# A graph network and ODE kernel: transposes of x moved to the head of the node unit, and two ScalarE steps moved ahead of the chunk's exponential

## What was changed

In each unit, TensorE's transposes of x tile `n + 4` go ahead of `update1` instead of behind it. On ScalarE, the copy of their high half, and the normalisation of x tile `n + 5`, go ahead of the exponential of chunk `n`; the copy stood behind that exponential, the normalisation behind the fourth step of mish. No instruction is added or removed, and VectorE's and GpSimd's programs are the same.

```diff
--- before.py
+++ after.py
@@ -989,16 +989,22 @@
             def nodes(j, b):
                 for q in range(S):
                     n, k = S * j + q, q % 2
-                    if has(j, q, 0):
-                        act.wait_ge(s["nz_up"], n + 1)
-                        if has(j, q, -2):
-
-                            act.wait_ge(s["u_done"], n - 1)
-                        nc.scalar.activation(mish[:, k, :], banks[q][:, 0:R], ACT.Exp).then_inc(s["ne_done"], 1)
                     if has(j, q, 4):
                         c, w = slot(b, q, 4)
                         act.wait_ge(s["xt_up"], n + 5)
                         nc.scalar.activation(xTh[:, c, :, w * P:(w + 1) * P], turned_of(4), ACT.Copy).then_inc(s["xt_hi"], 1)
+                    if has(j, q, 5):
+                        c, w = slot(b, q, 5)
+                        f = (q + 3) % S
+                        act.wait_ge(s["xf_done"], n + 6)
+                        nc.scalar.activation(xraw[:, c, w, :], xraw[:, c, w, :], ACT.Identity, bias=shift[:, f, 0:1],
+                                             scale=rstd[:, f, 0:1]).then_inc(s["xn_done"], 1)
+                    if has(j, q, 0):
+                        act.wait_ge(s["nz_up"], n + 1)
+                        if has(j, q, -2):
+
+                            act.wait_ge(s["u_done"], n - 1)
+                        nc.scalar.activation(mish[:, k, :], banks[q][:, 0:R], ACT.Exp).then_inc(s["ne_done"], 1)
                     if has(j, q, 0):
                         act.wait_ge(s["ne_done"], n + 1)
                         nc.scalar.activation(mish[:, k, :], mish[:, k, :], ACT.Square, bias=high_col[:, :],
@@ -1008,12 +1014,6 @@
                                              scale=0.5 / HIGH ** 2).then_inc(s["nl_done"], 1)
                         act.wait_ge(s["nl_done"], n + 1)
                         nc.scalar.activation(mish[:, k, :], mish[:, k, :], ACT.Exp, scale=-1.0).then_inc(s["nr_done"], 1)
-                    if has(j, q, 5):
-                        c, w = slot(b, q, 5)
-                        f = (q + 3) % S
-                        act.wait_ge(s["xf_done"], n + 6)
-                        nc.scalar.activation(xraw[:, c, w, :], xraw[:, c, w, :], ACT.Identity, bias=shift[:, f, 0:1],
-                                             scale=rstd[:, f, 0:1]).then_inc(s["xn_done"], 1)
                     if has(j, q, 0):
                         act.wait_ge(s["u_done"], n + 1)
                         if has(j, 0, -2 * S):
@@ -1795,20 +1795,20 @@
             def nodes(j, b):
                 for q in range(S):
                     n = S * j + q
-                    if has(j, q, 0):
-                        pe.wait_ge(s["xt_lo"], S * (j + 1))
-                        if q == 0:
-                            wait_apart(pe, s[AGG_IN[b]], loads_by_parity(j, b))
-                        if has(j, q, -4):
-
-                            pe.wait_ge(s["u_done"], n - 3)
-                        update1(b, q)
                     if has(j, q, 4):
                         c, w = slot(b, q, 4)
                         pe.wait_ge(s["xn_done"], n + 5)
                         if has(j, q, 3):
                             pe.wait_ge(s["xt_lo"], n + 4)
                         turn_tile(4, xraw[:, c, w, :], "xt_up")
+                    if has(j, q, 0):
+                        pe.wait_ge(s["xt_lo"], S * (j + 1))
+                        if q == 0:
+                            wait_apart(pe, s[AGG_IN[b]], loads_by_parity(j, b))
+                        if has(j, q, -4):
+
+                            pe.wait_ge(s["u_done"], n - 3)
+                        update1(b, q)
                     if has(j, q, -5):
                         m = n - 5
                         c, w = slot(b, q, -5)
```

More of the change, by code:

```diff
@@ L991, in nodes @@
                     n, k = S * j + q, q % 2
+                    if has(j, q, 4):
+                        c, w = slot(b, q, 4)
+                        act.wait_ge(s["xt_up"], n + 5)
+                        nc.scalar.activation(xTh[:, c, :, w * P:(w + 1) * P], turned_of(4), ACT.Copy).then_inc(s["xt_hi"], 1)
+                    if has(j, q, 5):
[4 more added lines that the diff above has]
+                                             scale=rstd[:, f, 0:1]).then_inc(s["xn_done"], 1)
                     if has(j, q, 0):
@@ L997, in nodes @@
                         nc.scalar.activation(mish[:, k, :], banks[q][:, 0:R], ACT.Exp).then_inc(s["ne_done"], 1)
[L998 to L1001, removed]
                     if has(j, q, 0):
@@ L1797, in nodes @@
                     n = S * j + q
+                    if has(j, q, 4):
+                        c, w = slot(b, q, 4)
+                        pe.wait_ge(s["xn_done"], n + 5)
+                        if has(j, q, 3):
+                            pe.wait_ge(s["xt_lo"], n + 4)
+                        turn_tile(4, xraw[:, c, w, :], "xt_up")
                     if has(j, q, 0):
@@ L1805, in nodes @@
                         update1(b, q)
[L1806 to L1811, removed]
                     if has(j, q, -5):
```

## The program it belongs to

```python
# x: (10000, 512), 5000 edges sorted by dst; mish(v) = v * tanh(softplus(v))
xn = layernorm(x)
h = mish(concat([xn[src], xn[dst], edge_attr]) @ W1 + b1)
messages = mish(h @ W2 + b2)
agg = segment_sum(messages, dst)
u = mish(concat([xn, agg]) @ W3 + b3)
y = xn + u @ W4 + b4
x = x + layernorm(y) * gamma + beta
# then an ODE (RK4, hidden size 32) over the 10000 rows as time steps,
# started from row 0 of layernorm(x); its states are added to x
out = x + ode_states(layernorm(x)[0])
```

## Baseline

| what | value |
|---|---|
| median of 3 runs | 1314.37 us (1312.96 to 1316.1) |
| profiled execution, its own time | 1312.93 us |
| its span | 1311.2 us |
| TensorE busy | 1148.2 us (88%) |
| ScalarE busy | 852.3 us (65%) |
| VectorE busy | 792.6 us (60%) |
| GpSimd busy | 617.1 us (47%) |

### One profiled run, no edit

How to read it: one execution, slowest core, us unless ns; L and a number is a source line. 1 busy time by engine, 2 the same in 40 slices (tenths; PEclk the granted TensorE clock), 3 DMA queues, 4 the chain that set the end, 5 groups by cost and what they waited for, 6 DMA issues and landing times.

```text
span 1311.2 us, 18876 instructions
## 1 busy us (share of the span) xinstructions
PE 1148.2 (88%) x5355; PEld 915.7 (70%) x5355; DVE 792.6 (60%) x1581; ACT 852.3 (65%) x1374; POOL 617.1 (47%) x756
## 2 busy tenths in 40 slices
PE   0669999999999999965349489999999999999994
PEld 0558888888888888744124168888888888888883
DVE  2557756666566565332226757777777777777754
ACT  1558768677677687442026277787778877787761
POOL 4330532423414411112000146777777877777777
PEclk9779999999999999976558689999999999999998
DMA  6797423323314321411403234556646664666433
GB/s 167 266 323 281 90 57 72 90 43 76 92 32 94 73 52 23 105 25 26 93 1 94 71 104 120 139 172 179 168 131 178 176 170 132 178 168 180 117 101 94
DMA packets 85811, 155.78 MB, mean 119 GB/s; under 512 B 45460, under 2 KB 48730, under 8 KB 77974
## 3 DMA queue, kind: packets, MB, share of 16 engines
q1 hardware_dynamic: 51204, 124.32, 33.2%
q0 software_dynamic: 34560, 30.90, 11.5%
HBM read 102.04 MB, written 52.97 MB: 118 GB/s over the span
## 4 chain that ended last, share of the span: by engine, by line
PE 77%; DMA 8%; ACT 5%; DVE 5%; POOL 3%; issue 2%; SPq 0%; POOLq 0%; DVEq 0%; ACTq 0%
PE bank L1529 31%; PE bank L1571 16%; PE bank L1784 16%; DMA message_sums<-zsum,sum_row_i 5%; PE bank L1533 5%; PE bank L1780 2%; PE bank L1731 1%; PE bank L1826 1%; PE bank L1724 1%; DMA times<-in_time_rule_dram 1%; DMA rows<-in_x_dram,dst_cur 1%; POOL rows L635 1%; POOL yb L727 1%; PE bank L1714 1%; PE bank L1597 1%
## 5 line engine op out<-in xcount | busy, mean ns | idle before, releaser
L645 POOL DMA_INDIRECT message_sums<-zsum,sum_row_i x40 | 80.9, 2023 | 237.2 <-DMA message_sums<-zsum,sum_row_i 174.3
L1571 PE MATMUL bank<-fTh,W1h 128*128 128x500 f32 x360 | 140.8, 391 | 12.2 <-DVE W1l L1054 12.2
L1529 PE MATMUL bank<-W4h,uTh 128*125 128x512 f32 x320 | 131.8, 412 | 0.0
L1784 PE MATMUL bank<-xTh,W3ah 128*128 128x500 f32 x320 | 131.7, 412 | 0.0
L1529 PE MATMUL bank<-W4l,uTh 128*125 128x512 f32 x320 | 126.6, 396 | 0.0
L1529 PE MATMUL bank<-W4h,uTl 128*125 128x512 f32 x320 | 126.4, 395 | 0.0
L1571 PE MATMUL bank<-fTh,W1l 128*128 128x500 f32 x320 | 125.5, 392 | 0.0
L1571 PE MATMUL bank<-fTl,W1h 128*128 128x500 f32 x320 | 125.4, 392 | 0.0
L1784 PE MATMUL bank<-xTh,W3al 128*128 128x500 f32 x320 | 125.3, 392 | 0.0
L1784 PE MATMUL bank<-xTl,W3ah 128*128 128x500 f32 x320 | 124.8, 390 | 0.0
L713 POOL TENSOR_SCALAR var_eps<-mv 125x2 f32<-125x2 f32 (+1 forms) x91 | 17.4, 191 | 216.9 <-DVE mv L1489 133.7
(11 more groups left out here) (256 smaller groups left out, 3211.3 us busy)
## 6 DMA issues: line engine op xcount, KB each, us to landing
message_sums<-b_bc SPq DMA_DIRECT2D x20, 1024.0 KB, 10.8
xraw<-in_x_dram SPq DMA_DIRECT2D x40, 448.0 KB
agg<-message_sums SPq DMA_DIRECT2D x20, 896.0 KB
ob<-in_x_dram SPq DMA_DIRECT2D x20, 896.0 KB
out_dram<-ob SPq DMA_DIRECT2D x20, 896.0 KB
tmp<-in_L_gnn_W_dram SPq DMA_DIRECT2D x4, 1024.0 KB, 6.8
steps_in<-sums_by_time SPq DMA_DIRECT2D x60, 62.5 KB
attr<-in_edge_attr_dram SPq DMA_DIRECT2D x20, 125.0 KB
```

Of the source, the lines that this page charges most:

```text
L645: nc.gpsimd.indirect_dma_start(message_sums[:, :], bass.IndirectOffsetOnAxis(ap=sum_row_i[:, q:q + 1], axis=0), zsum[:, q, :], None, compu ...
L1529: op = nc.tensor.matmul(to, l, r, start=(m == 0), stop=(m == len(passes) - 1))
L1571: op = nc.tensor.matmul(banks[m][:, 0:R], l, r, start=(n == 0), stop=(n == len(passes) - 1))
L1784: op = nc.tensor.matmul(banks[m][:, 0:R], l, r, start=False, stop=(n == len(passes) - 1))
```

## A guess before measuring

The prediction took TensorE to set the old 6.60 us unit and a 7.75 us dependence ring from exponential to next exponential to set the new one: 1314.4 + 69 x 1.15 (79) = 1393.7 us, predicted as 1394, range 1372 to 1412.

## Measured

The kernel now needs 7.1% more time.

The changed kernel takes 1407.14 us (median, 1405.37 to 1408.18) against 1313.19 us for the kernel before: 94.0 us slower, ratio 1.0711 (95% interval 1.0698 to 1.0725).

The account below looks back on a forecast made before the run.

Parts of the forecast that it names:

- TensorE bounds the steady part, and keeps its clock when it idles 1.15 us per unit: Steady node stage: TensorE busy all 50.00 us of a stretch, unit 6.60 us; idle 1.15 us per unit, it keeps its clock.
- The ring and its members: ScalarE, VectorE, GpSimd: exponential through `u`, y's statistics, shift and normalisation to next exponential, 7.75 us against 6.60 per unit.
- The link through y: GpSimd makes x's shift only after waiting for y's statistics, which VectorE makes after `u`; this puts y in the dependence.
- 69 units at 1.15 us, 79 us in all: Units 5 to 73, with both x and y in hand, each lose 1.15 us: 79 us together.
- No order of TensorE's own work can save much: TensorE in the steady node stage has no pause and the same matmuls stay, so reordering its work saves little.

## Review

### Why the prediction was right

**Main cause.** The change is 94.0 us slower because it put ScalarE's normalisation of the next x tile ahead of the chunk's exponential. With everything of ScalarE's part but that move, the kernel took 1314.7 us; with the move added it took 1405.6 us, and with TensorE's part on top 1407.1 us. The normalisation needs a shift that GpSimd makes only after y's statistics; these stand behind `u` on VectorE, and `u` behind the exponential of the chunk before. So one exponential had to wait for the last, round ScalarE, VectorE and GpSimd: 7.82 us in the trace, where TensorE needs 6.59 us per unit. Before, the same shift had slack: one ended at 1110.23 us, and the normalisation that used it started at 1112.37, 2.1 us later. The exponential behind that normalisation did not wait for the shift.

**TensorE bounds the steady part, and keeps its clock when it idles 1.15 us per unit: right there.** It was busy 350.00 of 350 us before at full clock, and 302.54 of 350 us after, still at full clock. In the first units it was not so: the mean granted clock from 766 to 804 us was 0.91 after, against 1.00 before.

**The ring and its members: right.** It was foreseen from the program order and the durations of the old trace, and its members held within 0.03 us, except the start of the next exponential behind the normalisation (0.72 us, not 0.65) and a handover of 0.04 us that was not counted:

| from start to start, unless said | forecast, us | after, us |
|---|---|---|
| exponential to square | 0.63 | 0.60 |
| square to `u` | 2.14 | 2.14 |
| `u` to end of y's statistics | 2.74 | 2.74 |
| to end of shift | 1.59 | 1.58 |
| to normalisation | not counted | 0.04 |
| normalisation to exponential | 0.65 | 0.72 |
| sum | 7.75 | 7.82 |

**The link through y: right, and shown.** With x's variance, power and shift made before the wait for y, the kernel took 1352.8 us; what then stayed was mostly GpSimd, 311.09 of 350 us busy. With its multiplication by gamma left out on top, the kernel took 1313.4 us, and TensorE was busy 350.00 of 350 us in the changed order.

**"69 units at 1.15 us, 79 us in all": too small by 15 us.** Two terms were mis-sized.
- The unit. The 69 units took 7.87 us on average, not 7.75, against 6.59: 88.4 us. 7.82 is the plain unit, but about one in four took 7.97 us, with a shift of 0.41 us instead of 0.26, and in much of the stage one in four took 7.91, with `u` 0.10 us later after the exponential.
- The first five units, which the sum put at nothing: 7.5 us. There y plays no part, and the ring without it is only 5.67 us long. But the unit before was shorter still, 4.3 us for the first three, with ScalarE busy 19.57 of 20 us: so the ring set the pace of the first three units as well, for 4.1 us. One unit that also holds ScalarE's step for the ODE's inputs lost 0.8 us. In the fifth, which lost 2.6 us, the exponential waited for the chunk itself: TensorE had waited 3.90 us for the low half of x, and then its products took 0.62 us instead of 0.39 for part of the chunk.

The last units, where no x was left to normalise, gave 3.1 us back, which the sum did not have either. -0.4 + 7.5 + 88.4 - 3.1 = 92.4 us is the difference of the two spans. The measured 1407 us lies in the range, 1372 to 1412 us, because the range was wide enough for both misses, and not because either was foreseen.

**"No order of TensorE's own work can save much": right, but it can cost.** The prediction did not look at what TensorE's part does alone. With it and ScalarE's old order the kernel took 1416.8 us: the transposes at the head of the unit wait for a normalisation that stood behind mish, and the next chunk and its exponential wait for the transposes, a ring of 7.65 us. In the whole change this ring is not closed: the transposes wait for a normalisation that now stands ahead of the exponential of the unit before, and no longer for that exponential. With the transposes at the head and the link through y and GpSimd's load both taken away, TensorE was busy 350.00 of 350 us. So each part of the change alone is 93 to 104 us slower, and the two together 94.

### What to carry to other kernels

Before moving a step ahead of another in one engine's program, follow its input back through all engines, one unit at a time, and see whether the step that it now precedes is among its sources in the unit before. If so, add up that ring from the old trace; it sets the pace once it is longer than the busiest engine's unit, however idle each member looks. Two steps that move together need the same look one by one: here each alone cost as much as both, by a ring of its own. Do it again for every phase of the pipeline, since at its ends both the ring and the unit that it has to beat are shorter. A shared instruction (here x and y in one variance) joins two chains; splitting it opens the ring, but the added instructions have to fit on their engine.

### What the runs showed of the hardware

- A small GpSimd step beside a VectorE operation with two SBUF inputs took longer. The variance took 0.19 us beside other work; it took 0.45 us when it started 0.25 us into the 0.65 us subtraction of `u`'s low half, and ended 0.05 us after it (1105.44 and 1105.39). That was with y's aggregation moved ahead of that subtraction. In the changed kernel the shift beside the subtraction for the ODE's inputs behaved the same (changed kernel's timeline):

```profile
1098.92 1.04 DVE L1518 TENSOR_TENSOR steps_lhs<-steps_in,steps_lhs 32x500 fp32r<-32x500 f32 x1
1099.63 0.41 POOL L718 TENSOR_SCALAR shift<-mv,rstd 125x1 f32<-125x1 f32 x1 [0.17 <-POOL rstd L715]
```

  It ended at 1100.04, 0.08 us after the subtraction; the same shift took 0.26 us in most other units. The Trainium skill, page "SBUF — State Buffer", section "SBUF: two separate sides", says that such a VectorE operation and a GpSimd operation that reads SBUF lock a shared pair of ports against each other for the whole instruction. By that rule, the trace agrees: both small steps ended just behind the VectorE operation. It would account for most of why moving y's aggregation ahead of the subtraction brought the changed kernel from 1407 to 1401 us and not to the expected 1376.
- TensorE's granted clock was lower where it idled more in the first units of the node stage, and stayed full in the steady part. From 766 to 804 us it was 1.00 before (34.61 of 38 us busy), 0.91 with the whole change (29.62 busy) and 0.64 with the transposes at the head of TensorE's unit and ScalarE as before (24.57 busy); from 900 to 1250 us it was 1.00 with the whole change, though TensorE idled 14% of that time. In the kernel with TensorE's transposes moved and nothing else, the lower clock made the first units 10.2 us long instead of 7.65.
